# New order lists for four interleaved tiles in all layers of a four-layer vision tower

## The edit

The four lists in ORDER are replaced by other orders of the same steps; CUTS stays. The note of the table that ScalarE holds, already kept from one tile to the next, is now cleared where the body of the loop begins.

```diff
--- before.py
+++ after.py
@@ -119,31 +119,31 @@
 CUTS = {0: ('k2', 'w7', 'pt'), 1: ('a.sm_scale', 'a.o_cp', 'sm_sub'), 2: ('S', 'm_sum', 'n1_aggr'), 3: ('e_max', 'av', 'ff1')}
 ORDER = {
     0:
-        "pt embed hcur k2 w7 n0_stats pc av n0_aggr n0_log n0_rstd s2 u2 oc m7 n0_norm f0_tr l7 f0_cp e7 k8 w2 m2 qv xr s8 "
-        "proj l2 u8 q_cp q_sq q_ss e2 w8 k3 q_floor s3 q_log h1 q_nrm q_add n1_stats u3 h_st m8 l8 n1_aggr n1_log q_rc q_n "
-        "n1_rstd e8 n1_norm q_tr q_dg f1_tr w3 f1_cp m3 gt k9 kx s9 g_cp u9 g_mx l3 e3 k4 g_sub w9 S s4 g_exp g_sum u4 K_exp "
-        "w4 g_rc g_p m9 g_s K_off g_gs m4 l9 s0 gg_top e9 u0 l4 gg_keys T1 gg_repl rm gg_mask w0 e4 rmu k5 rm_tr m0 g_pen im "
-        "s5 ix ix_mm l0 u5 g_sm e0 w5 ge_top ir m5 ge_keys uir ge_repl T3 ge_mask pos k1 T4 l5 e5 v s1 g_w u1 val sm_exp count "
-        "k6 w1 d_top m1 s6 u6 eq sm_sum send vb wm l1 w6 e1 sm_inv m6 l6 pn ws keep e6 k7 s7 u7 ",
+        "pt pc embed k2 s2 hcur w7 av u2 m7 n0_stats n0_aggr oc w2 n0_log n0_rstd l7 m2 e7 l2 e2 n0_norm f0_tr f0_cp k8 proj "
+        "qv s8 u8 k3 s3 h1 xr u3 n1_stats q_cp q_sq w8 h_st n1_aggr m8 w3 q_ss l8 n1_log n1_rstd q_floor n1_norm e8 k9 s9 m3 "
+        "q_log l3 q_nrm q_add u9 q_rc f1_tr e3 k4 f1_cp q_n gt q_tr s4 q_dg w9 m9 u4 l9 kx e9 w4 g_cp m4 g_mx l4 T1 g_sub rm "
+        "e4 g_exp S k5 rmu g_sum s5 u5 w5 g_rc rm_tr g_p im g_s K_exp ix g_gs ix_mm K_off gg_top ir m5 s0 gg_keys uir l5 u0 w0 "
+        "gg_repl T3 e5 m0 gg_mask g_pen T4 g_sm k6 ge_top s6 l0 ge_keys u6 e0 ge_repl v sm_exp k1 ge_mask pos g_w w6 s1 u1 m6 "
+        "val sm_sum vb count d_top sm_inv w1 l6 eq pn send e6 wm m1 l1 ws keep e1 k7 s7 u7 ",
     1:
-        "sm_sub vb y0 y1 sm_exp sm_sum a.sm_scale a.o_cp ys sm_inv n0_stats pn n0_aggr wide_v n0_log a.sm_max n0_rstd n0_norm "
-        "n1_stats pt wide_out a.sm_sub n1_aggr n1_log wv_cp n1_rstd n1_norm h1 n2_stats pc f0_tr n2_aggr a.sm_exp f0_cp n2_log "
-        "av a.sm_sum n2_rstd n2_norm n3_stats a.sm_inv wide_q oc n3_aggr n3_log a.px n3_rstd n3_norm proj x2 f3_tr h3 wq_cp "
-        "f3_cp n4_stats a.pt qkT h_st n4_aggr n4_log a.pc1 n4_rstd n4_norm f4_tr wide_k xr f4_cp kx gt a.pc0 a.pt2 g_cp q_dg "
-        "a.pc2 ge_top S ge_keys ge_repl ge_mask pos g_sub val sm_scale kp g_exp wk_cp count d_top a.av v g_w g_sum a.o eq ix "
-        "g_rc sm_max g_n a.S gather kw a.o_tr wm ws gi keep ",
+        "y0 y1 ys sm_sub a.o_cp n0_stats vb a.sm_scale n0_aggr wide_out sm_exp h1 sm_sum n0_log n0_rstd n0_norm n2_stats "
+        "n1_stats sm_inv n1_aggr pn wide_v n2_aggr a.sm_max n1_log pt n1_rstd n2_log n1_norm pc f0_tr f0_cp a.sm_sub av "
+        "n2_rstd wide_q wv_cp n2_norm a.sm_exp a.sm_sum oc n3_stats a.sm_inv n3_aggr n3_log a.px proj n3_rstd wq_cp n3_norm "
+        "a.pt f3_tr x2 h3 a.pc1 n4_stats a.pc0 h_st wide_k f3_cp a.pt2 qkT n4_aggr xr n4_log n4_rstd n4_norm a.pc2 wk_cp f4_tr "
+        "kx a.av q_dg f4_cp gt a.o g_cp gather ge_top ge_keys ge_repl S ge_mask a.o_tr pos g_sub sm_scale val kp g_exp count "
+        "d_top g_w g_sum eq ix g_rc g_n kw wm a.S ws v gi sm_max keep ",
     2:
-        "m_sum n1_aggr m_inv n1_log S n1_rstd y0 pn n1_norm pt y1 h3 n0_stats r1_sq pc1 pc0 av n0_aggr sm_max h_st n0_log "
-        "r1_log gather r1_rstd r1_norm n0_rstd f1_tr n0_norm f0_tr sm_sub f1_cp gt v g_cp oc1 f0_cp ge_top ge_keys ge_repl "
-        "ge_mask pos g_sub oc0 sm_exp sm_sum val vb g_exp count d_top qkT xr g_w g_sum eq ix g_rc sm_inv proj g_n mix_f wm ws "
-        "mix_a kx keep q_dg mix_b h1 n1_stats ",
+        "y0 y1 n0_stats n0_aggr m_sum n1_aggr n0_log m_inv n0_rstd n1_log S n0_norm n1_rstd f0_tr pn n1_norm f0_cp pt h3 "
+        "sm_max qkT r1_sq h_st pc1 r1_log r1_rstd pc0 gather r1_norm sm_sub f1_tr xr f1_cp kx av gt g_cp ge_top v ge_keys "
+        "ge_repl ge_mask oc1 oc0 q_dg pos sm_exp g_sub sm_sum val g_exp proj count d_top vb g_w g_sum eq ix g_rc sm_inv g_n wm "
+        "mix_f ws mix_a h1 keep mix_b n1_stats ",
     3:
-        "y0 e_max y1 ff1 y2 q_tr ff_s kx y3 q_dg p_sig ff_m p_one n0_stats p_inv n0_aggr n0_log p_amp n0_rstd av p_ph p_abs "
-        "n0_norm p_cos r1_sq d_s p_mul gather p_tmp d_m r1_log p_sig2 d_r p_one2 d_f r1_rstd o r2_sq r1_norm p_inv2 ff2 r2_log "
-        "h4 p_lin p_clip f1_tr r2_rstd p_dec r2_norm fo_tr f1_cp h_st v_x fo_cp n4_stats n4_aggr S lat n4_log n4_rstd P_m proj "
-        "lat_act n4_norm og f4_tr px ao big f4_cp x2 h3 r3_sq gt g_cp ge_top pt r3_log r3_rstd ge_keys ge_repl r3_norm big_cp "
-        "ge_mask pc1 f3_tr qk_sq pos pc0 pt2 g_sub f3_cp qk_ss val g_exp pc2 qk_log qk_rs count d_top g_w g_sum eq ix qk_n "
-        "g_rc qk_w g_n r_cos wm r_sin r_add ws keep e_min e_exp ",
+        "e_max y0 y1 y2 y3 ff1 ff_s n0_stats n0_aggr n0_log q_tr kx n0_rstd q_dg p_sig n0_norm p_one p_inv r1_sq r1_log "
+        "r1_rstd p_amp ff_m av p_ph p_abs d_s r1_norm gather p_cos d_m d_r p_mul d_f p_tmp f1_tr p_sig2 o ff2 r2_sq p_one2 "
+        "f1_cp r2_log p_inv2 lat r2_rstd p_lin r2_norm h4 lat_act fo_tr p_clip p_dec v_x fo_cp h_st n4_stats n4_aggr big proj "
+        "big_cp og qk_sq S ao qk_ss qk_log x2 qk_rs n4_log h3 n4_rstd r3_sq qk_n n4_norm qk_w f4_tr f4_cp P_m px gt r3_log "
+        "r3_rstd g_cp r3_norm ge_top ge_keys pt f3_tr ge_repl ge_mask pc1 pos g_sub r_cos r_sin val pc0 f3_cp pt2 g_exp count "
+        "d_top g_w r_add g_sum eq ix e_min g_rc pc2 e_exp g_n wm ws keep ",
 }
 
 
@@ -154,7 +154,7 @@
     return (i + c) * N - (c * N - k)
 
 
-def staged(eng, turn, S, layer, done):
+def staged(eng, turn, S, layer, done, body_begins=lambda: None):
 
     ways = WAYS // SIZE
     units = NT // SIZE
@@ -189,6 +189,7 @@
     for past in range(ways - 1):
         block(0, past)
     with eng.Fori(0, loops) as i:
+        body_begins()
         for past in range(ways - 1, 2 * ways - 1):
             block(i, past)
     for past in range(ways - 1, units + ways - 1 - ways * loops):
@@ -3017,7 +3018,7 @@
                 act.activation(hs[:, 1, :], hs[:, 0, :], ACT.Ln).then_inc(setup, 1)
                 act.wait_ge(setup, 6)
                 act.activation(hs[:, 2, :], hs[:, 1, :], ACT.Exp, scale=K["pos1"][:, 0:1]).then_inc(setup, 1)
-                here = [None]
+                here = {}
 
                 def table(step):
 
@@ -3027,9 +3028,9 @@
                         want = EXP_LN
                     else:
                         return
-                    if here[0] != want:
+                    if here.get("table") != want:
                         act.preload_act_table_set(want)
-                        here[0] = want
+                        here["table"] = want
 
                 def turn(i, done, half):
                     def go(c, step):
@@ -3103,7 +3104,7 @@
                         yield from turn_scalar(act, go, done, "f4", ps, 0, xT)
                         yield from router_scalar(act, go, done, B, E)
 
-                staged(act, turn, S, 3, done)
+                staged(act, turn, S, 3, done, here.clear)
 
             @block.gpsimd
             def _(pool):
```

## What the kernel has to compute

```python
h = tok(x)                                    # 16x16 patches @ W, plus position
h = h + L0_attn(layernorm(h)); h = h + L0_ffn(layernorm(h))   # 10 Sinkhorn rounds on the scores; 8 experts
h = h + L1_attn(layernorm(h)); h = h + L1_ffn(layernorm(h))   # softmax attention; then attention and 8 experts
h = h + L2_attn(layernorm(h)); h = h + L2_ffn(layernorm(h))   # positional attention; 16 experts
h = h + L3_attn(layernorm(h)); h = h + L3_ffn(layernorm(h))   # gated linear attention, silu FFN; 8 experts

# L3_attn, in part
latent = silu(rmsnorm(x) @ w_comp);  q, k, v = split(latent @ w_qkv)
q_f, k_f = elu(rope(rmsnorm(q))) + 1, elu(rope(rmsnorm(k))) + 1
gate = sigmoid(sem_amp * ctx_amp * cos(sem_phase - ctx_phase) * temperature)
x = x + rmsnorm(out_num / den) @ w_proj * silu(latent @ w_outgate)
x = x + silu(xn @ w1) * (xn @ w2) @ w3
```

## Where the time went without the edit

| | before |
|---|---|
| median of 3 runs | 4077.91 us (4057.71 to 4081.64) |
| the profiled execution, its own time | 4070.96 us |
| its span in the profile | 4069.2 us |
| granted clock, mean | 0.776 |
| PE busy | 3181.4 us (78%) |
| PE weight load busy | 2677.9 us (66%) |
| DVE busy | 2575.3 us (63%) |
| ACT busy | 1671.7 us (41%) |
| POOL busy | 1010.2 us (25%) |

### Its profile

One profiled execution on the slowest core, in us unless ns is written; L12 is line 12 of the kernel. 1 busy time (PEld: TensorE's weight loads), 2 busy tenths in 40 slices (PEclk: granted clock), 3 DMA queues, 4 the chain that ended last, 5 costly groups with the idle time before them and its releaser, 6 DMA issues. The chain is left out here.

```text
span 4069.2 us, 64040 instructions
## 1 busy us (share of the span) xinstructions
PE 3181.4 (78%) x19444; PEld 2677.9 (66%) x19444; DVE 2575.3 (63%) x6995; ACT 1671.7 (41%) x3958; POOL 1010.2 (25%) x1324
## 2 busy tenths in 40 slices
PE   4878878874859999999588688859937878885991
PEld 2555545544848888888588577658836767675991
DVE  3777677764754666666454688758845666663882
ACT  2444444432632333333243233336635555553550
POOL 1333333330010222121100455510033333331006
PEclk7667676766976999999689788879966666665995
DMA  6040531003520000000122011135510000002552
GB/s 233 7 177 7 213 137 45 15 7 85 155 84 5 14 16 15 13 16 10 44 74 61 21 31 31 28 110 163 164 36 16 16 18 19 16 18 59 172 173 62
DMA packets 188033, 263.17 MB, mean 65 GB/s; under 512 B 63041, under 2 KB 140927, under 8 KB 187650
## 3 DMA queue, kind: packets, MB, share of 16 engines
q1 hardware_dynamic: 128866, 220.54, 16.9%
q0 software_dynamic: 58880, 39.22, 4.2%
HBM read 140.04 MB, written 118.77 MB: 64 GB/s over the span
## 5 line engine op out<-in xcount | busy, mean ns | idle before, releaser
L1140 PE MATMUL L0ps<-L0t_kv,c_bmask 111*111 111x444 f32 x440 | 301.3, 795 | 61.3 <-POOL L0t_kv L1087 60.7
L1087 POOL TENSOR_TENSOR L0t_kv<-L0t_P,L0t_small 111x444 f32<-111x444 f32 x220 | 213.3, 971 | 411.2 <-DVE L0t_small L839 409.3
L829 DVE TENSOR_TENSOR L0t_kv<-L0t_P,L0t_vb 111x444 f32<-111x444 f32 x198 | 151.1, 763 | 93.2 <-ACT L0t_vb L1025 92.2
L1020 ACT ACTIVATE L0t_vb<-L0ps 111x444 f32<-111x444 f32 x220 | 118.1, 537 | 212.1 <-PE L0ps L1140 211.0
L3031 ACT ACT_TABLE_LOAD x137 | 175.8, 1283 | 2.4
L1140 PEld LDWEIGHTS L0ps<-L0t_kv,c_bmask 111*111 111x111 f32 x440 | 97.1, 254 | 118.1 <-POOL L0t_kv L1087 81.7
L2201 POOL DMA_INDIRECT L3t_yk<-y_rows,L3t_ixg x96 | 132.5, 1381 | 43.6 <-issue 26.0
L303 PE MATMUL L2ps<-L2t_kx,L2t_qx 96*111 96x296 f32 x264 | 114.0, 609 | 25.4 <-DVE L2t_kx L284 25.4
L257 PE MATMUL L3ps<-c_ident,L3t_V 111*96 111x111 f32 x132 | 34.3, 354 | 123.2 <-DVE L3t_V L248 123.2
L2187 POOL DMA_INDIRECT x_rows<-L2t_xs,L2t_ixc x88 | 121.8, 1384 | 35.4 <-issue 35.4
L3227 POOL DMA_INDIRECT out_rows<-y_rows,sent_rows x44 | 61.3, 1394 | 273.5 <-PEq L3219 260.4
(11 more groups left out here) (764 smaller groups left out, 10639.5 us busy)
## 6 DMA issues: line engine op xcount, KB each, us to landing
x_rows<-zero SPq DMA_DIRECT2D x18, 1920.0 KB
y_rows<-zero SPq DMA_DIRECT2D x18, 1920.0 KB
l3b_raw<-in_l_w SPq DMA_DIRECT2D x52, 576.0 KB
l2b_raw<-in_l_w SPq DMA_DIRECT2D x52, 432.0 KB
l0b_raw<-in_l_w SPq DMA_DIRECT2D x36, 360.0 KB
l2b_rows_in<-x_rows SPq DMA_DIRECT2D x52, 192.0 KB
y_rows<-l2b_rows_out SPq DMA_DIRECT2D x52, 192.0 KB, 2.0
cap_raw<-in_l_w SPq DMA_DIRECT2D x16, 576.0 KB, 7.1
```

The source lines that it names most:

```text
L829: dve.tensor_tensor(B[c]["kv"][:, :, :], B[c]["P"][:, :, :], B[c]["vb"][:, :, :], ALU.mult).then_inc(done[c], 1)
L1020: act.activation(B[c]["vb"][:, :, :].rearrange("p h m -> p (h m)"), ps[c][0:T, 1, 0:H * NTOK], ACT.Ln).then_inc(done[c], 1)
L1087: pool.tensor_tensor(B[c]["kv"][:, :, :], B[c]["P"][:, :, :], over(B[c]["small"][:, 6, :].unsqueeze(2), [T, H, NTOK]), ALU.mult).then_inc( ...
L1140: pe.matmul(ps[c][0:T, 1, 0:H * NTOK], K["bmask"][:, :], B[c]["kv"][:, :, :].rearrange("p h m -> p (h m)"), start=True, stop=True).then_in ...
```

## Expected

The prediction took no engine as full except TensorE in layer 1, with idle waits in layers 0 and 3 that order can set. From 4078 us it took 55 (35 in layer 3, 20 in layer 0): 4023 us, range 3925 to 4110.

## Timing with the edit

Change in run time: -2.8%.

| | before | after |
|---|---|---|
| median | 4067.81 us (4041.84 to 4081.64, 4 runs) | 3954.47 us (3941.08 to 3959.74, 4 runs) |
| ratio, 95% interval | | 0.9724 [0.9663, 0.9784] |
| the profiled execution, its own time | 4070.96 us | 3941.08 us |
| its span | 4069.2 us | 3939.3 us |
| granted clock, mean | 0.776 | 0.787 |

What follows compares the result with a forecast made beforehand.

Steps and rivals of the forecast that it cites:

- The direction and the cause, idle time of TensorE in layers 0 and 3 that a list can set: Tokens parts of layers 0 and 3: about 37 us of each 200 is TensorE idle time that step order can set.
- The table loads stay, and clearing the note of the held activation table costs nothing: ScalarE, layer 3: the 137 loads of 1283 ns stay; clearing at the loop's start adds one load a turn at most.
- Layer 3, 35 us as a share of VectorE's wait ahead of P_m: Layer 3: other steps fill VectorE's wait between S and P_m, 90 us over 22 tiles; 35 us counted as gain.
- Layer 0, 20 us because hcur: Layer 0, block head: k2 and s2 ahead of hcur spare VectorE's wait for embed; 20 of TensorE's some 150 us idle.
- Layer 1, nothing, because TensorE is nearly full: Layer 1's tokens part: TensorE busy 186 of 200 us at clock 0.94, so no gain counted.
- Layer 2, nothing, for the same reason: Layer 2's tokens part: TensorE busy 178 of 200 us at clock 0.86, nearly full, so no gain counted.
- The strongest way to the other side: Layers 0 and 3: a late step costs 2 us more a block, giving 4178 us; slower by over 1% had chance 0.21.

## Afterwards

### Why the kernel became faster, and what the prediction had right

The main cause: the new orders of the steps in layers 0, 1 and 3 let TensorE wait less, in layers 0 and 1 at a higher clock too, which takes 64, 51 and 45 us from them (each layer timed by its own matmuls on TensorE); the new list of layer 2 gives 30 us back. By the profiles that is 129.5 us of the 129.9 by which the spans differ. With all four old lists and the cleared note the kernel was as slow as before (ratio 1.0005), and with layer 2's old list beside the three new ones it was faster still, 3918.3 us against 3954.5. What a list is worth is made of two parts, idle time of TensorE and the clock that is granted behind it: 44 us of idle time and no clock in layer 3, 17 and 46 us in layer 0, 25 and 25 in layer 1, 17 won and 46 lost in layer 2. That the clock hangs on single waits, and not on their sum, two runs show for layers 1 and 2. With 14 unused products put into one wait of each tile, layer 1 with its old list rose from a clock of 0.88 to 0.94 and went from 777 to 761.5 us, and layer 2 with its new list rose from 0.73 to 0.87 (430 to 422.7 us, no more than its executions differ by). And with TensorE's old order of products in layer 2 beside the new order of the other engines, TensorE was idle as long as with the whole old list (62 and 59 us), but in single waits of up to 1.7 us for 1.3, and the same products took 409 us for 347. For layer 0's 46 us this is taken over, not shown: in layer 0 with its old list and the scores product S moved later, TensorE was idle 77 us more and its clock was higher all the same (0.70 for 0.68).

Point by point:

- *The direction and the cause, idle time of TensorE in layers 0 and 3 that a list can set.* Right, but too small: 4023 us was forecast, a fall of 55 us, and the measured fall is 113 us by the medians. By the profiles TensorE is idle 103 us less and, at a higher clock, busy 25 us less, and the sum had no term for the clock. That 3954 us lies within 3925 to 4110 is luck in part: of the two layers that were put at nothing, one won 51 us and the other lost 30.
- *The table loads stay, and clearing the note of the held activation table costs nothing.* Right: 137 loads of 1283 ns in both, and the clearing alone, with the old lists, gave 4070.5 us against 4063.9.
- *Layer 3, 35 us as a share of VectorE's wait ahead of P_m, the masking of the scores.* The size was near (44.5 us) and the wait did go, but it was not what held the layer, so the near size is luck. With P_m and px (which expands its result) alone moved back in the old list, VectorE's wait fell from 91.4 us in 22 times to one of 4.9, and layer 3 took 709.1 us for 711 to 713, hardly a gain. P_m's place is needed but not enough: with P_m alone put back behind the scores product S in the new list, layer 3 took 715.6 us, the whole gain lost. The idle time that counts is TensorE's (154 to 110 us). Ahead of the transposes of the normed tiles and of q it waited 77.2 and 33.0 us in 600 us of layer 3 before; in 560 us after, the first is 10.4 us and the second is gone, and waits of 26.8 and 21.1 us ahead of other transposes came for them. Which steps of the list bring that about is not shown.
- *Layer 0, 20 us because hcur, VectorE's first step of a tile, no longer waits for TensorE's embed.* This step failed in its reason and its size. In the steady blocks of before VectorE did not wait at hcur: its line shows 21.1 us in 3 waits of up to 7.2 us over 750 us of layer 0, and after the change the same three stand ahead of a Sinkhorn product (19.6 us in 3). What did go is TensorE's wait ahead of rm_tr, the transpose of the row maxima: 51.6 us in 22 before and 4.7 us in 2 after, since the scores product S of another tile now runs while VectorE makes its operand. Other waits grew, that for GpSimd's product in the Sinkhorn rounds from 40.0 to 69.2 us in the steady part, so TensorE is idle only 17 us less in all; the other 46 us are the clock (0.68 to 0.74). With S put back behind kx the wait was 44.2 us in 22 again, and layer 0 took 978.8 us for 861.3. As in layer 3, moving S later in the old list takes the wait away and does not bring the gain (971.9 us for 925).
- *Layer 1, nothing, because TensorE is nearly full.* Failed: 51 us. A busy share of 93% was taken for a limit, but busy time stretches when the clock is low. TensorE waited 39.6 us in 20 times ahead of wide_v, about 2 us a block, and at 13 of the 18 waits over 1.5 us its clock was at half for 3 to 7 us. The new list has that wait no more, 25 us of idle time and 25 us of busy time less (clock 0.88 to 0.91). It takes the rest of the list: with wide_out alone moved ahead of wide_v in the old list that wait went too, and layer 1 took 912.5 us.
- *Layer 2, nothing, for the same reason.* Failed to the other side: 30 us lost. TensorE's idle time of 43 us is less than the 60 of before, but in every other block it comes in one wait of 1.88 us, and behind each of these nine the clock was half for 17 us, where before it was half for 3 to 7 us at a time.
- *The strongest way to the other side, a step placed late that holds all four tiles.* It did not happen in the change; it is what the moves of single steps brought about: wide_v put ahead of wide_out in the new list of layer 1 cost 319 us, far more than the 2 us a block that was counted for such a case, because 242 us of it are slower products.

What is not settled: why the clock, once at half, stays there for 3 to 7 us in one place and 17 to 40 us in another though TensorE is never idle in between; why it also falls where TensorE has not waited (at 2,327 us of the kernel after, for some 3 us) and stayed full at 5 of the 18 waits over 1.5 us ahead of wide_v; why layer 0's clock rose, and layer 3's stayed at 0.64 with 44 us less of waiting; and which steps of layer 2's new list, taken together, bring its waits about. Moving f1_tr alone (444.6 us) or giving TensorE its old order (469.1 us) did not help; only the whole old list did (405.2 us).

### What to carry to other kernels

Read a stretch by idle time, busy time and granted clock together: where the same instructions take longer to be busy, the engine is not full but slow, and its short waits are a place to look. A wait that is seen to go is no gain yet: in three layers the wait that stood out was taken away by one move, and the layer was no faster, as another took its place. An order list is worth what it does as a whole; a single good move in a bad list, or one step put back in a good one, cost up to 319 us here, so judge lists by the measured time of each stage, and keep or drop them stage by stage. Where stages run one after another, one kernel can carry one experiment in each, with an untouched stage as control.

### What the runs showed of the hardware

- TensorE's granted clock had two levels in these traces, 1.00 and 0.50 of full speed, that is 2.4 and 1.2 GHz. It fell shortly after waits as short as 1.1 to 1.9 us: in layer 2, 1.3 us after TensorE was back at work from a wait of 1.88 us, and 1.3 us after one of 1.08 us. Such a wait is neither enough nor needed: at 5 of 18 waits over 1.5 us in layer 1 of the kernel before it stayed full, and at 2,327 us of the kernel after it fell for some 3 us in the midst of products (busy 2.00 of the 2 us ahead). The Trainium skill, "TensorE: Matmul & The Clock Gate", section "HAM oscillation — how this bites in real kernels", describes a loop in which the wait for each tile's transfer makes the next one start at the low clock; the trace agrees in kind, with a wait of 1.88 us and half the clock behind it in every other block of layer 2, and 388 us of busy time at 0.73 where the old list has 342 at 0.83. The waits here are for another engine's step, not for a transfer.
- The same page's section "What's actually happening" says that "the default state is throttled, and activity releases the throttle." Here activity alone did not release it soon: with wide_out moved in the old list of layer 1, TensorE was busy for 40.00 of 40 us at a clock of 0.50.
- Adding 308 products of 111x111 (616 matmul records, some 70 us of busy time) to a layer raised its clock from 0.88 to 0.94 in one and from 0.73 to 0.87 in the other, and did not make either slower: 761.5 us for 777, and 422.7 for 430.
- An fp32 product has two matmul records in these traces and a transpose one: 22 tiles with 14 added products of 111x111 each show 616 records, and 22 tiles with six transposes each show 132.
- From one execution to another a layer's length held within 3 to 14 us (layer 0 with the new list 858.5 to 872.0 us in five profiles, layer 3 667.6 to 670.9, layer 2 with the old list 400.6 to 408.8 in four), so stage lengths told layers apart that medians of the whole kernel could not.
